# Weight pieces 1 to 5 staged in fp32, four projection groups moved ahead, casts later and ring heads before the bias, in a fused attention and feed-forward kernel

### What does this kernel compute?

```python
xn = layernorm(x)                        # x: 8 x 4096 x 1024, fp32
qkv = xn @ w_qkv                         # 1024 x 3072
# windows of 4 tokens, one every 2 tokens; 8 heads of 128
win = qkv[:, idx]                        # idx = starts[:, None] + arange(4)
q, k, v = split(win, 3)
attn = softmax(q @ k^T / 32)             # inside a window
y = (attn @ v) @ w_out + b_out
s = zeros; s[:, idx] += y                # windows overlap, so tokens add up
h = relu(xn @ W_fc.T) ** 2               # 4096 wide
r = h @ W_proj.T
g = silu(mean over 5 steps of the spikes of a leaky neuron fed with r)
out = x + s * g
```

### What does the change do?

Pieces 1 to 5 of w_qkv are loaded as fp32 by the sync engine's queue into two staging buffers (stA where wo lies later, stB where pw, pwT, oT and stt lie later). VectorE casts the first four of each piece's eight row blocks, ScalarE the other four. Piece 0 is cast by DMA as before. Pieces 1 and 2 are issued after the third normalise. Pieces 3 to 5 are issued when the piece two before has been cast. The query-key groups 8, 9, 12 and 13 of super tile 1 move from steps 2 and 3 into the first block, and the block's value groups go by halves. The turns of x tiles 4 to 7 come earlier. GpSimd's casts of feed-forward weights run from step 3 to 27 and no longer from step 1 to 26. The copies of ring heads come before the bias of their step.

```diff
+AHEAD = (8, 9, 12, 13)
...
-    first = [("qk", 0, h) for h in range(16)] + [("v", i, nh) for i in range(4) for nh in range(2)]
+    first = [("qk", 0, h) for h in range(16)] + [("qk", 1, h) for h in AHEAD]
+    first += [("v", i, nh) for nh in range(2) for i in range(4)]
...
+        now = [g for g in now if g not in first]
...
+CASTS, _n = {}, 0
+for _i in range(3, 28):
+    CASTS[_i] = range(_n, _n + (2 if _i in range(6, 27, 3) else 1))
+    _n = CASTS[_i][-1] + 1
...
+    sb("stA", [128, 8 * 512], F32, 50176)
+    sb("stB", [128, 8 * 512], F32, 185344)
...
     def tensor_engine(E):
+        def weights_there(n, kc):
+            if n == 0:
+                if kc == 0:
+                    E.wait_ge(d_w[0], 16)
+            elif kc == 0:
+                E.wait_ge(v_cv, n)
+            elif kc == 4:
+                E.wait_ge(a_cv, n)
...
-            if n in (17, 19, 21, 23):
-                turn_xn_tile(4 + (n - 17) // 2)
+            if n in (11, 12, 14, 15):
+                turn_xn_tile({11: 4, 12: 5, 14: 6, 15: 7}[n])
...
+        def convert(n):
+            E.wait_ge(d_w[n], 16)
+            E.activation(wq3[:, 4:8, 512 * n: 512 * (n + 1)], staged(n)[:, 4:8, :], AF.Copy).then_inc(a_cv, 1)
...
-            if n in (15, 17, 19, 21):
-                rstd(4 + (n - 15) // 2)
-        rstd(8)
+            if n in (8, 10, 12, 14, 24):
+                rstd({8: 4, 10: 5, 12: 6, 14: 7, 24: 8}[n])
+            if n in (2, 5, 10, 17, 20):
+                convert({2: 1, 5: 2, 10: 3, 17: 4, 20: 5}[n])
...
-        for t in range(4, 8):
-            statistics(t)
-            normalise(t)
-            if t > 4:
-                take_xn(t - 1)
+        def convert(n):
+            E.wait_ge(d_w[n], 16)
+            E.tensor_copy(wq3[:, 0:4, 512 * n: 512 * (n + 1)], staged(n)[:, 0:4, :]).then_inc(v_cv, 1)
+        convert(1)
+        convert(2)
+        statistics(4)
+        normalise(4)
+        statistics(5)
+        normalise(5)
+        take_xn(4)
+        convert(3)
+        statistics(6)
+        normalise(6)
+        take_xn(5)
+        statistics(7)
+        normalise(7)
+        take_xn(6)
         take_xn(7)
+        convert(4)
+        convert(5)
         statistics(8)
...
+            if i % 8 == 7 and i < 24:
+                ring_heads(i // 4 + 1)
             if i == 2:
                 E.wait_ge(d_bo, 16)
             if i + 1 not in EARLY:
                 for _k, t, nh in AFTER[i]:
                     add_bias(t, nh)
-            if i % 8 == 7 and i < 24:
-                ring_heads(i // 4 + 1)
...
-        for t in range(4, 8):
-            if t % 2 == 0:
-                E.wait_ge(d_w[2 + (t - 4) // 2], 16)
-            load_x(t)
-        E.wait_ge(d_w[5], 16)
+        def load_piece(n):
+            if n >= 3:
+                E.wait_ge(v_cv, n - 2)
+                E.wait_ge(a_cv, n - 2)
+            E.dma_start(staged(n), src[:, :, 512 * n: 512 * (n + 1)]).then_inc(d_w[n], 16)
+        E.wait_ge(v_xn, 3)
+        load_piece(1)
+        load_piece(2)
+        load_x(4)
+        load_x(5)
+        load_piece(3)
+        load_x(6)
+        load_x(7)
+        load_piece(4)
+        load_piece(5)
...
-        for n in range(6):
-            E.dma_start(wq3[:, :, 512 * n: 512 * (n + 1)], src[:, :, 512 * n: 512 * (n + 1)]).then_inc(d_w[n], 16)
-        E.wait_ge(d_x[0], 16)
+        E.dma_start(wq3[:, :, 0:512], wqkv_d.rearrange("(k p) c -> p k c", p=128)[:, :, 0:512]).then_inc(d_w[0], 16)
+        E.wait_ge(v_cv, 5)
+        E.wait_ge(a_cv, 5)
...
-        for i in range(27):
+        for i in range(28):
             step_begins(i)
             due(i)
-            if i > 0:
-                cast(i - 1 + min(6, (i + 2) // 4))
-            if i % 4 == 1 and i < 24:
-                cast(i + min(6, (i + 2) // 4))
+            for n in CASTS.get(i, ()):
+                cast(n)
```

More of the change, by code:

```diff
@@ L243, in build_program @@
     p_d, p_s, p_t, p_o, p_y = (sem("p_" + n) for n in ("d", "s", "t", "o", "y"))
[L245 to L251, removed]
+    a_w, a_cv, a_d, a_e, a_ln, a_rs, a_pt, a_ot, a_g = (
+        sem("a_" + n) for n in ("w", "cv", "d", "e", "ln", "rs", "pt", "ot", "g"))
+    v_me, v_cv, v_d, v_va, v_xn, v_xt, v_sm, v_cd, v_pw, v_dup, v_h, v_ac, v_ot = (
+        sem("v_" + n) for n in ("me", "cv", "d", "va", "xn", "xt", "sm", "cd", "pw", "dup", "h", "ac", "ot"))
     PIECES = (range(18, 27), range(16, 18), range(0, 16), range(27, 32))
@@ L264, in x_landed, with staged @@
         return (d_x0[t], 16) if t < 8 else (d_x[(t - 8) % 3], 16 * ((t - 8) // 3 + 1))
+    def staged(n):
+        return A["stA" if n % 2 == 1 else "stB"][:].rearrange("p (k c) -> p k c", k=8)
+    wq3 = A["wq"][:].rearrange("p (k c) -> p k c", k=8)
     def tensor_engine(E):
+        def weights_there(n, kc):
[6 more added lines that the diff above has]
+                E.wait_ge(a_cv, n)
         def xn_ready(s):
@@ L282, in dense @@
                 if kind == "qk":
-                    if kc == 0 and w == 0 and part % 4 == 0:
-                        E.wait_ge(d_w[part // 4], 16)
-                    if kc == 0 and part == 0:
+                    if w == 0 and part % 4 == 0:
+                        weights_there(part // 4, kc)
+                    if kc == 0 and part == (AHEAD[0] if w == 1 else 0):
                         xn_ready(w)
@@ L291, in dense @@
                 elif kind == "v":
-                    if kc == 0 and w == 0:
-                        E.wait_ge(d_w[4 + part], 16)
+                    if w == 0:
+                        weights_there(4 + part, kc)
                     if kc == 0 and part == 0:
@@ L525, in scalar_engine @@
             for n, g in enumerate(BEFORE[i][2:]):
-                if n == 3 and i + 10 < NT:
+                if n == len(BEFORE[i]) - 3 and i + 10 < NT:
                     rstd(i + 10)
@@ L779, in sync_engine @@
             load_x(t)
-        for t in range(4, 8):
-            if t % 2 == 0:
-                E.wait_ge(d_w[2 + (t - 4) // 2], 16)
-            load_x(t)
-        E.wait_ge(d_w[5], 16)
+        src = wqkv_d.rearrange("(k p) c -> p k c", p=128)
+        def load_piece(n):
[13 more added lines that the diff above has]
+        load_piece(5)
         for t in range(8, 11):
@@ L871, in gpsimd_engine, with store_xn @@
     def gpsimd_engine(E):
-        wq3 = A["wq"][:].rearrange("p (k c) -> p k c", k=8)
-        src = wqkv_d.rearrange("(k p) c -> p k c", p=128)
         E.wait_ge(d_x0[0], 16)
-        for n in range(6):
-            E.dma_start(wq3[:, :, 512 * n: 512 * (n + 1)], src[:, :, 512 * n: 512 * (n + 1)]).then_inc(d_w[n], 16)
-        E.wait_ge(d_x[0], 16)
+        E.dma_start(wq3[:, :, 0:512], wqkv_d.rearrange("(k p) c -> p k c", p=128)[:, :, 0:512]).then_inc(d_w[0], 16)
+        E.wait_ge(v_cv, 5)
+        E.wait_ge(a_cv, 5)
+        def store_xn(s):
+            if s < 2:
+                E.wait_ge(v_xt, 4 * s + 4)
+            else:
+                E.wait_ge(d_tx[0], 16 * turned(4 * s + 2))
+                E.wait_ge(d_tx[1], 16 * turned(4 * s + 3))
+            E.dma_start(xn_sc[s, :, :].rearrange("p (k c) -> p k c", k=8),
+                        xnT[:, :, 512 * (s % 2): 512 * (s % 2) + 512]).then_inc(d_xs[s % 2], 16)
+        store_xn(0)
+        store_xn(1)
         E.dma_start(A["wo"][:].rearrange("p (k c) -> p k c", k=8),
@@ L891, in gpsimd_engine @@
         prB = A["prB"][:].rearrange("p (f c) -> p f c", f=16)
[L893 to L900, removed]
         def due(i):
-            if i < 2:
-                store_xn(i)
-            elif i % 4 == 3 and i < 24:
+            if i % 4 == 3 and i < 24:
                 store_xn((i + 5) // 4)
```

### What does the profiler show before the change?

How to read it: one execution, slowest core, us unless ns; L and a number is a source line. 1 busy time by engine, 2 the same in 40 slices (tenths; PEclk the granted TensorE clock), 3 DMA queues, 4 the chain that set the end, 5 groups by cost and what they waited for, 6 DMA issues and landing times.

```text
span 1414.1 us, 19786 instructions; the slowest of 8 cores (1411.0 to 1414.1 us)
## 1 busy us (share of the span) xinstructions
PE 1383.6 (98%) x6920; PEld 651.1 (46%) x6920; DVE 666.8 (47%) x1177; ACT 363.5 (26%) x635; POOL 50.4 (4%) x65
## 2 busy tenths in 40 slices
PE   7799999999999999999999999999999999999998
PEld 4344444444444454444444444444444444444444
DVE  2266565555553473363363264264255246245345
ACT  3243333333332243203103202202302301301311
POOL 1000010000000010000000000000000000000002
PEclk9899999999999999999999999999999999999999
DMA  9999779878776267031032032022023012002103
GB/s 171 197 183 183 148 146 155 133 173 141 146 121 141 53 209 238 1 122 57 1 105 75 1 105 75 1 86 93 1 67 112 1 53 101 26 26 87 38 1 105
DMA packets 100800, 137.06 MB, mean 97 GB/s; under 512 B 58208, under 2 KB 64736, under 8 KB 99680
## 3 DMA queue, kind: packets, MB, share of 16 engines
q1 hardware_dynamic: 79344, 89.65, 23.3%
q0 software_dynamic: 21360, 46.14, 18.6%
HBM read 113.89 MB, written 46.14 MB: 113 GB/s over the span
## 4 chain that ended last, share of the span: by engine, by line
PE 94%; DMA 4%; DVE 1%; issue 1%; POOL 0%; ACT 0%; SPq 0%; DVEq 0%; ACTq 0%; POOLq 0%
PE pD L309 31%; PE pS L435 16%; PE pO L435 15%; PE pD L289 13%; PE pD L300 8%; PE pD L318 8%; DMA wq<-w_qkv 3%; PE pS L350 1%; PE pO L375 1%; DVE acc L716 0%; DMA xs<-x 0%; POOL wq L876 0%; PE pT L361 0%; PE pT L339 0%; DVE acc L713 0%
## 5 line engine op out<-in xcount | busy, mean ns | idle before, releaser
L661 DVE TENSOR_TENSOR hsb<-hrl 128x512 bf16<-128x512 bf16 x256 | 108.0, 424 | 292.1 <-ACT hrl L458 292.0
L458 ACT ACTIVATE hrl<-pD 128x512 bf16<-128x512 f32 x256 | 152.9, 597 | 351.2 <-PE pD L309 343.3
L289 PE MATMUL pD<-xnT,wq 128*128 128x512 bf16 x1024 | 230.3, 379 | 2.3 <-DMA wq<-w_qkv 1.4
L309 PE MATMUL pD<-xnc,fcA 128*128 128x512 bf16 x1024 | 223.8, 379 | 0.0
L309 PE MATMUL pD<-xnc,fcB 128*128 128x512 bf16 x1024 | 222.3, 379 | 0.0
L309 PEld LDWEIGHTS pD<-xnc,fcB 128*128 128x128 bf16 x1024 | 100.4, 98 | 120.7
L309 PEld LDWEIGHTS pD<-xnc,fcA 128*128 128x128 bf16 x1024 | 99.8, 98 | 119.8
L289 PEld LDWEIGHTS pD<-xnT,wq 128*128 128x128 bf16 x1024 | 97.7, 98 | 110.5 <-issue 3.2
L300 PE MATMUL pD<-wq,xnT 128*128 128x512 bf16 x528 | 124.4, 390 | 8.8 <-DMA wq<-w_qkv 6.5
L318 PE MATMUL pD<-wo,oT 128*128 128x512 bf16 x512 | 115.7, 379 | 1.3 <-ACT oT L494 1.3
L435 PE MATMUL pS<-prB,hsb 128*128 128x512 bf16 x512 | 116.1, 379 | 0.0
(11 more groups left out here) (77 smaller groups left out, 818.0 us busy)
## 6 DMA issues: line engine op xcount, KB each, us to landing
xi<-x SPq DMA_DIRECT2D x32, 512.0 KB, 5.3
out<-xi SPq DMA_DIRECT2D x31, 512.0 KB, 3.2
xt<-x SPq DMA_DIRECT2D x24, 512.0 KB, 7.2
xn_sc<-xnT POOLq DMA_DIRECT2D x8, 1024.0 KB, 8.3
st_sc<-stt SPq DMA_DIRECT2D x32, 256.0 KB, 3.3
wpr_sc<-w_projT POOLq DMA_DIRECT2D x16, 512.0 KB, 8.2
xnc<-xn_sc SPq DMA_DIRECT2D x8, 1024.0 KB, 8.6
sti<-st_sc SPq DMA_DIRECT2D x32, 256.0 KB, 5.5
```

The costliest lines, as they stand in the source:

```text
L289: mm = E.matmul(bank[:], A["wq"][:, base: base + 128], xnT[:, kc, c0: c0 + 512], start=(kc == 0), stop=(kc == 7))
L309: mm = E.matmul(bank[:], A["fcA" if part < 16 else "fcB"][:, w0: w0 + 128], A["xnc"][:, x0: x0 + 512], start=(kc == 0), stop=(kc == 7))
L458: E.activation(dst, pD[n % 3][:], AF.Relu if kind == "fc" else AF.Copy).then_inc(a_d, 1)
L661: E.tensor_tensor(A["hsb"][:, c0: c0 + 512], hr, hr, ALU.mult).then_inc(v_h, 1)
```

### How long did it take before?

| what | value |
|---|---|
| time, median of 3 runs | 1416.78 us (1416.32 to 1417.1) |
| profiled execution, its own time | 1415.61 us |
| span of its slowest core (core 0) | 1414.1 us |
| spans of the eight cores | 1411.0 to 1414.1 us |
| TensorE matmul busy | 1383.6 us, 98% |
| VectorE busy | 666.8 us, 47% |
| ScalarE busy | 363.5 us, 26% |
| share of the chain that ended last: TensorE, DMA | 94%, 4% |

### What did the forecast say?

TensorE, busy 98% of the span, was taken to bound the kernel. About 10 us from the first block plus most of 4.4 us of ring-head waits, less 1 us for thinner steps, gave 13 us less: 1404 us, range 1397 to 1411.

### What happened to the run time?

The edit hardly moved the run time (-0.39%).

The changed kernel takes 1412.07 us (median of five runs) against 1416.78 us. The ratio is 0.9961, with a 95% interval of 0.9950 to 0.9973, so it is faster by 0.4% (about 5.5 us), where 12.8 us were forecast. In some runs the cores of one die show a lower granted clock than the others; those runs are left out of every ratio and of the medians that follow, which for the changed kernel makes 1411.07 us.

What follows compares the result with a forecast made beforehand.

Steps and rivals of the forecast that it cites:

- holes and slow matmuls of TensorE before 92 us: From the first projection at 20.38 to 91.69 us: about 16 us lost, in a stretch of 71.3 us.
- three waits for ring heads: Three score waits, 4.4 us in all: most was to go with ring heads ahead of the bias.
- 10 us for the first block: Stretch before 92 us: waits and slow matmuls removed, less 5.5 us of new waits, a gain of about 10 us.
- the thinner steps: Steps 2 and 3, thinner after the change, may cost 1 us.
- Both waits for value weights: Waits on pieces 4 and 5, 3.97 and 2.52 us: to go with their slow matmuls, about 10 us.
- The idle time in step 0: Step 0: 2.31 us on ScalarE was to go, as VectorE has tiles 8 and 9 done before the scores.
- The new waits: Estimated to take back 5.5 us: piece 3 3 us, the last turn 1.5, slow clock 1.
- the 1 us for a slow clock behind the new waits: Part of the 5.5 us that new waits take back: 1 us for slow clock.
- fp32 pieces hardly land sooner: Before 92 us DMA is nearly full (0.89) and fp32 pieces read as many bytes; the gain is from the order.
- The fear that the sync engine's queue moves fp32 pieces at under 200 GB/s: Strongest way to be slower: each piece stalls the projections and the clock falls again, 1421 us; chance of slower 0.05.

### Why was the prediction right about the direction and wrong about the size?

The forecast was 1404 us, in a range of 1397 to 1411, and the kernel took 1412.07, against 1416.78 before: faster, by 0.4% and not by 0.9%.

**The main cause.** The new schedule of the feed-forward casts puts two casts into step 15, where GpSimd also stores a normalised super tile and the sync engine turns x twice. The transposed softmax weights of that step landed 13.4 to 16.2 us after their issue, and with one cast less 6.7 to 8.2. TensorE stood idle for them on every core, on six of the eight it then ran slow matmuls, and the step took 2.7 to 7.0 us longer than before. With one of the two casts moved one step later and nothing else changed, the step fell back to 14.7 us on all eight cores and the kernel took 1406.14 us, inside the forecast range; the median with the pair was 1411.07. The cast costs 4 to 5 us. The two 95% intervals of the ratios, 0.9950 to 0.9973 and 0.9913 to 0.9952, overlap by a little, but no time with the cast moved (1405.23 to 1407.09) reaches one with the pair (1410.01 to 1412.43), and the step times agree.

**The step of the prediction that failed: a missing term.** The prediction added up the holes and slow matmuls of TensorE before 92 us and three waits for ring heads, and took every loss by the change to lie in the first steps. It gave the casts "from step 3 to 27" no term, although they were in the diff; what stood there was a loss of 4 to 5 us of the kernel's time in one step near 300 us. A schedule with a pair every third step, laid over a store every fourth, must meet somewhere; writing both lists side by side shows step 15. The Trainium skill, page "DMA: Bandwidth & Descriptors", section "Issuing engines are not separate DMA queues", says that DMAs of the sync and GpSimd engines run on the same 16 DMA engines and interleave. The trace agrees: on core 5 GpSimd's extra cast delays the sync engine's transpose by 8.5 us (16.2 less 7.7).

**Ring heads: the size right, the side effect missed.** In three rounds of scores TensorE waited, 4.4 us in all, for copies of ring heads, and most of that was to go when the copies come before the bias. Alone in the kernel before, the reordering saved 4.8 us (1411.57 against 1416.34), nearly as much as the whole change. But the wait had hidden late weights: the pair of casts in step 15 cost the kernel before 0.4 us, within noise, and 3.7 us with the ring heads in front. TensorE asks for the weights 1.65 us sooner (18.6 and not 20.3 us after scores 15), and then waits for them.

**The first block: right, with other parts.** The prediction had 10 us for the first block and 1 us back for the thinner steps, 9 in all. At scores 4, where the work done is equal, the kernel was ahead by 8.8 us on the mean core. Both waits for value weights went, and the granted clock from 50 to 60 us rose from 0.63 to 1.00. The idle time in step 0 went too, by the path foreseen: VectorE took up the scores 0.7 us after their start, and 5.6 us before the change, when it was busy with tiles 8 and 9. The new waits came to 6.7 us on the slowest core, where 5.5 were estimated: 2.5 us for piece 1, which had no term (issued at 16.6 us, its cast began only at 28.7), 2.3 for piece 3 and 1.9 around the last turn. So the sum came out well in part by luck: one wait was missing from it, and the 1 us for a slow clock behind the new waits did not come on that core. That fp32 pieces hardly land sooner was right: the cast of the last piece began at 62.5 us, and TensorE's wait for that piece ended at 59.8 before the change; now it needs the piece later. The fear that the sync engine's queue moves fp32 pieces at under 200 GB/s did not come true: 345 GB/s from 30 to 40 us on core 4, pieces and x tiles together.

**Later casts were worth something after all.** With the old schedule of casts in the changed kernel there was no stall in the step after scores 16, but the kernel took 1411.09 us: the lead at scores 4 shrank from 8.5 us (later casts, no pair in step 15) to 3.6. With the casts of steps 1 and 2 the DMA share from 100 to 110 us was 1.10 to 1.48 over the cores, and 0.25 to 0.62 without them. The kernel before, with the same early casts, has 1.00 to 1.12 there and, in its profile, waits for weights of 0.7 us at most, so the casts alone do not make the wait; what they meet in the changed kernel was not separated. The later schedule thus gave about 5 us at the start and took about 5 back in one step.

**One core is not eight.** The sum was made on one core. The mean span fell by 7.2 us (1412.7 to 1405.5), that of the slowest core by 3.6 (1414.1 to 1410.5), as the cores wait for DMAs at different steps and by different amounts. With the pair in step 15 taken apart the mean core is ahead by 11.6 us at the last scores, near the 13 of the sum. But two cores still wait 3.0 and 3.3 us for weights right after scores 4 and lose 4.8 and 5.1 us in that step. They are the two slowest: the slowest span is 1405.6 where the mean is 1401.1.

What stays open: why the weights land later in the full change (up to 16.2 us) than with the same number of casts and the ring heads in front in the kernel before (up to 13.4), and which transfer delays the weights after scores 4.

### What carries over to other kernels?

When a change moves background transfers, write down for every step what each queue issues, and look for the step where the lists meet: one cast in the wrong step cost 4 to 5 us, nearly as much as the whole change won (5.5). A wait that is removed may have been hiding a late transfer; ask what the engine will want next, and how much earlier. Where the time is that of the slowest of several cores, read the step times of all of them, since DMA waits that are small on average, and fall on different cores, set the end.

### What did the runs show of the hardware that was not expected?

When the DMA engines are full, the transfers of the sync engine's queue are late and GpSimd's much less. On core 5, with the pair of casts in step 15 and with one of them moved, the transposed weights landed 16.2 and 7.7 us after issue, the x tile issued behind them 17.3 and 6.9, and the turn of x behind that 22.4 and 6.7 (the latter a median of two). GpSimd's store took 6.8 and 6.9, its first cast 12.6 and 10.0. Core 5 after, in stretches of 8 and 10 us (engines' busy us, granted clock, DMA share, GB/s; the share is the packets' time over the time of 16 engines, and it passes 1 here):

```profile
30.00:40.00 10.00, 10.00 (x48) 4.49 (x47) 3.23 (x5) 5.44 (x10) 0.00 (x0) 1.00 1.01 344
...
296.00:304.00 8.00, 8.00 (x45) 3.86 (x44) 3.65 (x8) 1.73 (x5) 0.00 (x0) 1.00 1.22 120
304.00:312.00 8.00, 2.76 (x17) 1.35 (x16) 4.20 (x11) 1.39 (x3) 0.68 (x1) 0.97 1.19 118
312.00:320.00 8.00, 8.00 (x35) 3.55 (x34) 2.12 (x4) 3.04 (x6) 0.00 (x0) 0.82 1.27 121
```

The stretch with fp32 weight pieces and x tiles moves 344 GB/s at a share of about 1; the stretches with casts and transposes move 118 to 121 GB/s at a share of 1.2 to 1.3. A full DMA share thus says little about the bytes moved. The first number lies near a page's figure: the Trainium skill, "DMA: Bandwidth & Descriptors", section "Specifications", gives an HBM limit of about 358 GB/s for a core.

The idle time of 5.24 us is followed by a granted clock of 0.82 in the next stretch, and 16 matmuls took 4.89 us. After the idle times of 2.52 and 2.29 us on core 4, and of 2.45 us with the pair and the ring heads in the kernel before, the matmuls ran at full pace (3.62 us for 16 in the last case), while 2.31 us before the change was followed by matmuls that lagged (5.30 us for 16). In the stalled step of the changed kernel 3.21 us on core 2 was followed by 16 matmuls at full pace (3.62 us) and 3.14 us on core 1 by 16 that took 5.30 us. So the length of the hole alone does not tell whether the clock falls.
